# Attention scores as float32 products on four 32-row tiles of TensorE, with q kept twice and four score banks

## The edit

The split into halves, the pick matrices, the stacking products and their eight jobs in each batch are gone. Wq and Wk have their columns reordered once per layer so that head 8m + 4a + r lies in rows 32r + 16a of chunk m. q is copied out of PSUM twice, each time with a scale per row that is zero for the other head of the 32-row pair; k is copied once. Scores are float32 products with 32 rows, four heads at a time on four row tiles, each into a bank of its own. For the four score banks the misc banks go from two to one, and the two banks of the weighed v to the two halves of one, each half copied out by itself.

```diff
-    AT = dict(moments=0, aggregate=1, normalise=2, q2=0, k2=1, q3=2, k3=3, inT=4, back0=5, back1=5, q=6, k=7, v=9,
-              heads=9, q0=11, k0=11, q1=13, k1=13, out=15)
-    ORDER = (["q2", "q3", "yT", "back1", "q", "v", "q0", "q1", "out"],
-             ["k2", "k3", "cT", "back0", "k", "heads", "k0", "k1"])
+    AT = dict(moments=0, aggregate=1, normalise=2, yT=3, cT=4, q=5, back0=6, back1=7, k=8, v=9, heads=10, out=12)
+    ORDER = [job for job in AT if job not in ("moments", "aggregate", "normalise")]
...
-        high = {k: sb(k + "_high", [P, DT, S], F32R) for k in "qk"}
-        low = {k: sb(k + "_low", [P, DT, S], F32R) for k in "qk"}
-        stacked = {k: sb(k + "_stacked", [P, H // 2, S], F32R) for k in "qk"}
...
-        pick = {kind: sb("pick_%s_%s" % kind, [P, P // PAIR, P], F32R) for kind in COPIES}
+        q_of = [[sb(f"q{i}_half{a}", [P, DT, S]) for a in range(2)] for i in range(2)]
+        kT = [sb(f"kT{i}", [P, DT, S]) for i in range(2)]
+        own_half = sb("own_half", [P, 2])
...
-        p_s = [ps(f"scores{i}") for i in range(2)]
+        p_s = [ps(f"scores{i}") for i in range(QUAD)]
         p_t = [ps(f"probsT_ps{i}") for i in range(2)]
-        p_o = [ps(f"out{i}") for i in range(2)]
-        p_m = [ps(f"misc{i}") for i in range(2)]
+        p_o = ps("out")
+        p_m = ps("misc")
...
-                def stack(k, g, job, b, n):
...
-                    for i, pair in enumerate((2 * g, 2 * g + 1)):
-                        m, r = divmod(pair, P // PAIR)
-                        for half, kind in ((high[k], "high"), (low[k], "low")):
-                            last = pe.matmul(p_m[bank][:, i * S:(i + 1) * S], pick[k, kind][:, r, :], half[:, m, :],
-                                             start=kind == "high", stop=kind == "low")
...
-                def scores_of_two(b, par, h):
-
-                    if h % 4 == 0:
-                        n = b if h >= 8 else b - 1
-                        read(pe, f"q{h // 4}", n)
-                        read(pe, f"k{h // 4}", n)
-                    if h >= 2 or not fixed(b) or b:
+                def scores_of_quad(b, par, h):
+
+                    if h == 0:
+                        read(pe, "q", b - 1)
+                        read(pe, "k", b - 1)
+                    if h or not fixed(b) or b:
 
                         pe.wait_ge(max_done, b * H + h)
+                    m, a = divmod(h // QUAD, 2)
                     for t in range(QT):
                         at, keys = SPAN[t]
-                        for i in range(2):
-                            r = i * STACK
-                            last = pe.matmul(p_s[i][:, at:at + keys], stacked["q"][r:r + STACK, h // 2, t * P:(t + 1) * P],
-                                             stacked["k"][r:r + STACK, h // 2, 0:keys], start=True, stop=True)
+                        for r in range(QUAD):
+                            rows = slice(r * PAIR, (r + 1) * PAIR)
+                            last = pe.matmul(p_s[r][:, at:at + keys], q_of[par][a][rows, m, t * P:(t + 1) * P],
+                                             kT[par][rows, m, 0:keys], start=True, stop=True)
...
-                        if h < H and h % 2 == 0:
-                            scores_of_two(b, par, h)
+                        if h < H and h % QUAD == 0:
+                            scores_of_quad(b, par, h)
...
-                def copy_high(k, b):
-
-                    filled(act, k, b)
-                    act.activation(high[k][:], two_of(0 if k == "q" else 1), ACT.Copy,
-                                   scale=SCALE if k == "q" else 1.0).then_inc(high_done[k], 1)
+                def copy_q(b, par):
+
+                    filled(act, "q", b)
+                    for a in range(2):
+                        last = act.activation(q_of[par][a][:], two_of(), ACT.Copy, scale=own_half[:, a:a + 1])
+                    last.then_inc(bank_read, 1)
...
-                def copy_outT(b, o):
-
-                    act.wait_ge(pv_done, b * GROUPS + (o + 1) * 2)
+                def copy_outT(b, g):
+
+                    o, half = divmod(g, 2)
+                    act.wait_ge(pv_done, b * GROUPS + g + 1)
                     if not fixed(b) or b >= 1:
                         filled(act, f"back{o}", b)
-                    act.activation(outT[o][:].rearrange("p g s -> p (g s)"), p_o[o][:], ACT.Copy).then_inc(outT_done, 1)
-
-                def copy_stacked(job, b):
-                    filled(act, job, b)
-                    g = int(job[1])
-                    act.activation(stacked["q"][:, 2 * g:2 * g + 2, :], two_of(0), ACT.Copy).then_inc(bank_read[0], 1)
+                    act.activation(outT[o][:, half, :], p_o[:, half * S:(half + 1) * S], ACT.Copy).then_inc(outT_done, 1)
...
-                def copy_low(k, b):
-
-                    bank = 0 if k == "q" else 1
-                    dve.wait_ge(high_done[k], b + 2)
-                    dve.scalar_tensor_tensor(low[k][:], two_of(bank), SCALE if k == "q" else 1.0, high[k][:].bitcast(F32),
-                                             ALU.mult, ALU.subtract).then_inc(bank_read[bank], 1)
-
-                def copy_stacked(job, b):
-                    filled(dve, job, b)
-                    g = int(job[1])
-                    dve.tensor_copy(stacked["k"][:, 2 * g:2 * g + 2, :], two_of(1)).then_inc(bank_read[1], 1)
+                def copy_k(b, par):
+
+                    filled(dve, "k", b)
+                    dve.tensor_copy(kT[par][:], two_of()).then_inc(bank_read, 1)
...
-                            probs[:, h % RING, at:at + keys], p_s[h % 2][:, at:at + keys],
+                            probs[:, h % RING, at:at + keys], p_s[h % QUAD][:, at:at + keys],
...
+                dve.wait_ge(loaded_w, 4 * 16)
+                for i, k in enumerate("qk"):
+                    for c in range(DT):
+                        for m in range(DT):
+                            dve.tensor_copy(
+                                w[k][:, c, m * P:(m + 1) * P].rearrange("p (r a d) -> p a r d", a=2, d=DK),
+                                kT[i][:, c, m * P:(m + 1) * P].rearrange("p (a r d) -> p a r d", a=2, d=DK)
+                            ).then_inc(w_ordered, 1)
```

More of the change, by code:

```diff
@@ L236, in attention @@
         x_complete = sem("x_complete")
-        picks_zeroed = sem("picks_zeroed")
-        picked = sem("picked")
+        halves_added = sem("halves_added")
+        halves_marked = sem("halves_marked")
+        w_ordered = sem("w_ordered")
         stats_done = sem("stats_done")
@@ L244, in attention @@
         y_kept = sem("y_kept")
-        bank_filled = [sem(f"bank_filled{i}") for i in range(2)]
-        bank_read = [sem(f"bank_read{i}") for i in range(2)]
-        high_done = {k: sem(k + "_high_done") for k in "qk"}
+        bank_filled = sem("bank_filled")
+        bank_read = sem("bank_read")
         scores_done = sem("scores_done")
@@ L258, in attention, with jobs @@
         x_stored = [sem(f"x_stored{i}") for i in range(2)]
-        def jobs(bank, b):
-            return [j for j in ORDER[bank] if (0 <= b < B if j in OWN else 1 <= b if j in LATE else b < B - 1)]
+        def jobs(b):
+            return [j for j in ORDER if (1 <= b if j in LATE else b < B - 1)]
         def ahead(job, b):
-            bank = 0 if job in ORDER[0] else 1
             if fixed(b):
-                return bank, sum(len(jobs(bank, n)) for n in range(-1, b)) + jobs(bank, b).index(job)
-            n = len(ORDER[bank])
-            return bank, b * n + (len(jobs(bank, -1)) + len(jobs(bank, 0)) - n + ORDER[bank].index(job))
+                return sum(len(jobs(n)) for n in range(-1, b)) + jobs(b).index(job)
+            n = len(ORDER)
+            return b * n + (len(jobs(-1)) + len(jobs(0)) - n + ORDER.index(job))
         def filled(eng, job, b):
-            bank, n = ahead(job, b)
-            eng.wait_ge(bank_filled[bank], n + 1)
+            eng.wait_ge(bank_filled, ahead(job, b) + 1)
         def read(eng, job, b):
-            bank, n = ahead(job, b)
-            eng.wait_ge(bank_read[bank], n + 1)
+            eng.wait_ge(bank_read, ahead(job, b) + 1)
         def bank_free(pe, job, b):
-            bank, n = ahead(job, b)
+            n = ahead(job, b)
             if not fixed(n) or n:
-                pe.wait_ge(bank_read[bank], n)
+                pe.wait_ge(bank_read, n)
         def copied(eng, b, h):
@@ L310, in due @@
         def due(h, first, last):
-            return [job for job, at in AT.items() if at == h and not (first if job in LATE else last and job not in OWN)]
+            return [job for job, at in AT.items() if at == h and not (first if job in LATE else last)]
         def group_at(b, h, first):
@@ L322, in x_of, with two_of @@
             return sh.x[:, bass.ds(n * QT + t, 1), :].rearrange("p o c -> p (o c)")
-        def two_of(bank):
-            return p_m[bank][:].rearrange("p (c s) -> p c s", c=2)
+        def two_of():
```

(104 more changed lines are left out.)

46 lines of the change are left out of this document (13 added, 33 removed).

## The computation

```python
B, S, D, H, DK = 32, 256, 256, 16, 16

def cross_attention(y, ctx, Wq, Wk, Wv, Wo, extra):      # y: x normalised over its channels
    q = split_heads(y @ Wq.T)                            # B, H, S, DK
    k = split_heads(ctx @ Wk.T)
    v = split_heads(ctx @ Wv.T)
    scores = einsum('bhqd,bhkd->bhqk', q, k) / sqrt(DK) + extra
    p = softmax(scores, axis=-1)
    o = einsum('bhqk,bhkd->bhqd', p, v).transpose(0, 2, 1, 3).reshape(B, S, D)
    return o @ Wo.T

x = x + cross_attention(layernorm(x), ctx, *L0, causal_mask)
x = x + layer0_ffn(layernorm(x))
x = x + cross_attention(layernorm(x), ctx, *L1, bias)    # bias: B, H, S, S
x = x + layer1_ffn(layernorm(x))
```

## Baseline

| | before |
|---|---|
| time, median of 3 runs | 4256.4 us (4253.06 to 4260.6) |
| time of the profiled execution | 4265.31 us, span 4263.6 us |
| TensorE (PE) busy | 3389.8 us, 80% |
| TensorE weight load (PEld) busy | 2771.9 us, 65% |
| VectorE (DVE) busy | 2811.3 us, 66% |
| ScalarE (ACT) busy | 2157.3 us, 51% |
| mean granted clock of TensorE | 0.885 of full speed |

### Profiler output for the unedited kernel

The page is one execution under the profiler, slowest core; times in us unless marked ns, Lnnn a source line. Parts: engine busy times, 40 slices in busy tenths (PEclk is TensorE's granted clock), DMA queues, the critical chain, the costliest instruction groups (busy, mean ns, idle before and its releaser), DMA issues. The chain is left out here.

```text
span 4263.6 us, 85121 instructions
## 1 busy us (share of the span) xinstructions
PE 3389.8 (80%) x24298; PEld 2771.9 (65%) x24299; DVE 2811.3 (66%) x9877; ACT 2157.3 (51%) x4547; POOL 805.0 (19%) x949
## 2 busy tenths in 40 slices
PE   8888988986611699978888888886888884699991
PEld 6676766765500588856666666664777773488881
DVE  6766767777887544367777777776777756644445
ACT  5666666666500455556666666665433343344440
POOL 0000000002300311010000000001333322555550
PEclk9999999997555799989999999998999975699996
DMA  1000000000100223054444444443000012222227
GB/s 41 15 20 15 20 15 16 20 11 26 57 0 0 101 92 99 30 157 142 147 140 143 141 146 141 146 140 110 11 21 15 19 57 81 76 73 73 74 74 262
DMA packets 265627, 316.29 MB, mean 74 GB/s; under 512 B 20640, under 2 KB 241696, under 8 KB 264992
## 3 DMA queue, kind: packets, MB, share of 16 engines
q1 hardware_dynamic: 237584, 251.24, 18.6%
q0 software_dynamic: 19200, 52.45, 4.0%
q10 hardware_dynamic: 8592, 10.09, 0.7%
HBM read 252.24 MB, written 61.47 MB: 74 GB/s over the span
## 5 line engine op out<-in xcount | busy, mean ns | idle before, releaser
L610 ACT ACTIVATE att_probs<-att_probs,att_negmax 128x256 f32<-128x256 f32 (+1 forms) x2048 | 849.8, 473 | 625.2 <-DVE att_negmax L776 625.0
L537 PE MATMUL att_probsT_ps<-ident,att_probs 128*128 128x128 f32 x3584 | 584.7, 289 | 147.9 <-DVE att_probsT L787 81.5
L537 PEld LDWEIGHTS att_probsT_ps<-ident,att_probs 128*128 128x128 f32 x3584 | 402.2, 144 | 249.2 <-issue 65.8
L1779 DVE TENSOR_TENSOR ffn_hT_low<-ffn_h,ffn_hT_high 128x512 fp32r<-128x512 f32 x256 | 200.8, 788 | 327.9 <-ACT ffn_hT_high L1698 327.9
L1693 ACT ACTIVATE ffn_h<-ffn_h_ps,ffn_b 128x512 f32<-128x512 f32 x256 | 176.4, 689 | 439.1 <-PE ffn_h_ps L1640 438.8
L776 DVE CUSTOM_DVE_ANT_0 att_probs<-att_scores,att_bias 128x256 f32<-128x256 f32 x1024 | 374.5, 420 | 20.7 <-issue 20.5
L1651 PE MATMUL ffn_o_ps<-ffn_w_high,ffn_hT_high 128*128 128x256 f32 x1024 | 298.5, 292 | 84.5 <-DVE ffn_hT_low L1779 69.4
L398 POOL TENSOR_TENSOR att_vareps<-att_meanvar,eps 128x2 f32<-128x2 f32 x64 | 12.3, 192 | 1809.5 <-DVE att_meanvar L697 1809.5
L787 DVE COPY att_probsT<-att_probsT_ps 128x384 f32<-128x384 f32 (+1 forms) x512 | 316.6, 618 | 9.6 <-DVE att_stats L693 7.1
L776 DVE CUSTOM_DVE_ANT_0 att_probs<-att_scores,att_mask 128x128 f32<-128x128 f32 (+1 forms) x1024 | 307.2, 353 | 19.1 <-issue 19.0
L521 PE MATMUL att_scores<-att_k_stacked,att_q_stacked 64*128 64x256 f32 (+1 forms) x2048 | 258.0, 331 | 52.5 <-DVE att_negmax L776 52.3
(11 more groups left out here) (284 smaller groups left out, 8594.1 us busy)
## 6 DMA issues: line engine op xcount, KB each, us to landing
att_bias<-in_fside_Bx16xSxS SPq DMA_DIRECT2D x512, 256.0 KB, 2.8
att_ctx<-in_ctx SPq DMA_DIRECT2D x64, 256.0 KB, 3.0
ffn_raw_w<-in_L_ffn_w SPq DMA_DIRECT2D x16, 1024.0 KB, 6.6
combine_row<-rows_out SPq DMA_DIRECT2D x32, 512.0 KB, 10.9
x_res<-in_x SPq DMA_DIRECT2D x32, 256.0 KB, 2.9
rows_in<-L0rows_z SPq DMA_DIRECT2D x32, 256.0 KB, 2.1
rows_out<-ffn_o SPq DMA_DIRECT2D x16, 512.0 KB, 3.6
x_kept<-x_res SPq DMA_DIRECT2D x32, 256.0 KB, 2.9
```

The source lines that it names most:

```text
L537: last = pe.transpose(p_t[h % 2][:, to:to + P], probs[:, h % RING, at:at + P], sh.ident[:])
L610: last = act.activation(out, out, ACT.Exp, bias=negmax[:, h % RING, t:t + 1], scale=-1.0)
L1779: dve.tensor_tensor(hT["low"][:, f % HRING, :], h[:, f % 2, :], hT["high"][:, f % HRING, :].bitcast(F32), ALU.subtract).then_inc(h_low, 1)
```

## Forecast, written ahead of the run

The prediction took TensorE, with in-order pipeline waits, to bound both attentions. TensorE loses 6.3 us a batch, 2.6 is taken back, 3.7 kept in 64 batches: 4256 - 237 = 4020 us, range 3900 to 4180.

## On the chip

The edit cost 4.0% of the run time.

| | before | after |
|---|---|---|
| time, median | 4258.5 us (4253.06 to 4262.22) | 4428.7 us (4418.56 to 4431.88) |
| span of the profiled execution | 4263.6 us | 4426.0 us |
| mean granted clock of TensorE | 0.885 | 0.860 |

The kernel is slower: ratio 1.0397, 95% interval 1.0376 to 1.0418. The loss lies in the two attentions. The stage behind the first one starts at 1111.2 us instead of 1021.6 (+89.6), and the last product with v of the second starts at 3103.7 us instead of 2943.4 (+160.3 in all), so the first attention lost about 90 us (2.8 a batch) and the second about 71 (2.2 a batch). A batch of the second attention takes 36.8 us instead of 34.6 (from VectorE's first step on the scores of the first batch to that of the last).

A forecast was written before the change was run, and what follows sets the result against it.

The forecast's parts named there:

- TensorE's work binds both attentions: Both attentions: bound by TensorE plus in-order pipeline waits; TensorE busy 180 and 176 of 200 us.
- the batch must shorten because all three engines lose work: Each attention batch: TensorE, VectorE and ScalarE all fall, so the batch must shorten, but not by 6.3 us.
- The size of the removed work: Stacking in each batch: 32 products removed, weight loads alone 207 ns each, 6.6 us in all.
- TensorE's busy time at 24.4 us a batch: Second attention: TensorE falls by some 6.3 us a batch, from 30.7 to about 24.4 us.
- four row tiles overlap, 4.3 us a batch: Scores: if four row tiles overlap as four column tiles do, four quads take 4.3 us, against 4.0 us a batch now.
- The strongest counter-case named beforehand: Scores: float32 row tiles do not overlap, quads take 15 us a batch, kernel about 4540 us; slower given 0.11.
- VectorE and ScalarE lose 3.4 and 1.9 us a batch: Copies in each batch: VectorE falls from 25.9 to 22.5 us, ScalarE by 1.9 us to about 20.7.
- The clock: Both attentions: steady state read at a clock of 0.97, with no term for a change.
- 2.6 us a batch are given back to the single misc bank and to VectorE's pace: Each batch: VectorE nearly as binding, eight jobs share one misc bank and TensorE waits for copies; 2.6 us taken back.
- 3.7 us shorter: Net gain kept in each of 64 attention batches: 3.7 us, 237 us in all.
- the 6.3 us that the prediction took off TensorE: Each batch: stacking products gone and quads at 4.3 us, so TensorE's work falls by some 6.3 us.

## Review

### Why the prediction was wrong

The forecast was 4020 us, range 3900 to 4180; measured were 4428.7 us, slower by 170 us instead of faster by 237.

**The main cause.** The work did leave the engines, but the kernel did not run at the pace of any engine's work. In the changed kernel each group of four heads' scores is issued at the start of the slot in which VectorE needs it, behind all that stands in TensorE's queue for the slot before. For heads 4 to 7 these are the transposes of the freshly normalised input, which the change hangs on slot 3 (before, on slot 4, behind the scores of that slot), and the products with v. VectorE waits for the scores (119 us of 600 in the second attention, 24 before; more than half of it before head 4), TensorE waits for VectorE (65 us for the copies of the transposed probabilities, 29 before), and TensorE, idle for up to 3.1 us there, goes to half clock and does the next products in nearly twice the time. Issuing the same four-head scores one slot earlier, nothing else changed, gave 4230.4 us: 198 us back, more than the whole loss. Hanging the input transposes and the jobs behind them one slot later, with the scores left where they were, gave 4306.6 us, 122 us back.

This explains the loss, not the whole distance to the forecast. With the scores early the kernel is 28 us faster than before, and with idle products put into TensorE's gaps as well, at a clock of 0.98 and 1.00, it takes 4209.5 us, some 190 us above the forecast. What holds it there stays open.

**That TensorE's work binds both attentions, and that the batch must shorten because all three engines lose work: wrong, and the step that failed most.** It was read from TensorE 90 and 88% busy. A share of that size holds modelled ends and work done in time that would otherwise be waiting. With 24 of the 32 stacking products a batch taken out of the kernel before, and nothing else, the time fell by 33 us, not by the 184 us that 24 products at 0.12 us in 64 batches are. In the second attention TensorE's waits grew from 71 to 102 us in 600 and the clock fell from 0.97 to 0.95. Most of the stacking was done in time that brought nothing when it was freed.

**The size of the removed work: too large.** The prediction priced 32 stacking products by the duration of their weight loads, 0.207 us each, 6.6 us a batch. Those loads overlap with the products. In the timeline of the kernel before, the second product of a burst starts 0.20 us after the first and the later ones 0.12 us after each other, and the whole burst of eight holds TensorE for 1.13 us, until the products with v start:

```profile
506.68 0.36 PE L461 MATMUL att_misc<-att_q_high,att_pick_q_high 128*128 128x256 f32 x1
507.12 0.28 PE L461 MATMUL att_misc<-att_q_low,att_pick_q_low 128*128 128x256 f32 x1
507.24 0.28 PE L461 MATMUL att_misc<-att_k_high,att_pick_k_high 128*128 128x256 f32 x1
507.36 0.28 PE L461 MATMUL att_misc<-att_k_low,att_pick_k_low 128*128 128x256 f32 x1
```

A burst of four holds it for 0.65 us in the median. Four bursts of four and two of eight are some 4.9 us a batch.

The Trainium skill, page "TensorE: Matmul & The Clock Gate", section "Part 2: What happens when you issue a matmul", says that the load of the next weights runs while the current product does. By that rule a price by load durations counts overlapped time, and the trace agrees: a load is recorded with 0.207 us and the products follow one another every 0.12 us.

The forecast had TensorE's busy time at 24.4 us a batch of the second attention. It was 29.3 us, against 30.5 before. With the gaps filled and the clock at 1.00 it was 30.0 us, of which seven filling products of 0.47 us are 3.3. So by this estimate the changed work is 26.7 us at full clock, a saving of 3.8 us and not 6.3, and the slow clock ate 2.6 us of it.

**That four row tiles overlap, 4.3 us a batch: right.** It was carried over from four column tiles (1.07 us for sixteen records) without a row on row tiles. The next work of TensorE starts 1.07 us after a quad of full length, 4.3 us a batch for four of them; a quad's busy time was 1.15 us. One float32 product of full height takes 0.47 us (four of them, two records each, take 1.89 us in a projection), which would be 3.8 us for eight. The strongest counter-case named beforehand, row tiles that run one after the other, with 4540 us, did not happen; the time went up for another reason. The Trainium skill, page "TensorE: Matmul & The Clock Gate", section "Part 3: Packing small matmuls — row/col tiling", gives a speedup of 3.07 for four row tiles with 512 columns. Here, with float32 and 256 columns, 3.8 / 1.07 is 3.5, and the measurement decides.

**That VectorE and ScalarE lose 3.4 and 1.9 us a batch: right in size, of no use.** In the second attention VectorE's busy time fell from 25.7 to 22.6 us a batch and ScalarE's from 22.5 to 20.6, while the batch went from 34.6 to 36.8 us.

**The clock: no term for it, and it moved.** The prediction reads 0.97 and prices everything at it. It fell to 0.89 and 0.92. With seven idle products a batch put into the gaps, and the scores left where they were, it was 1.00, and the kernel took 4311.3 us: 117 of the 170 us came back by that alone. That is hardly a second cause beside the order: with the scores issued early, filling the remaining gaps brought only 15 to 21 us more (4209.5). The gaps come mostly from the order, and the clock turns a gap of 3 us into further lost time: after it the granted clock was 0.50 for 5 us, and the same four-head scores took 2.09 us instead of 1.15. The Trainium skill, page "TensorE: Matmul & The Clock Gate", section "HAM oscillation — how this bites in real kernels", names the pattern: a wait between two bursts of products puts the engine back to half rate, and the next burst starts slow. The trace agrees.

**That 2.6 us a batch are given back to the single misc bank and to VectorE's pace: a loss of this kind was named, and far undersized.** The batches did not get 3.7 us shorter but 2.2 to 2.8 us longer. Against the 6.3 us that the prediction took off TensorE, 8.5 to 9.1 us a batch were given back, and against the 3.8 us of the estimate above 6.0 to 6.6. The place of the scores in TensorE's queue was not among the reasons named. How much of the loss is the single bank alone (the one PSUM bank through which the input transposes and the projections now pass, two before) is not settled. It is not needed for the loss of the changed kernel, since 4230.4 us are reached with one misc bank. It can matter all the same: with float32 scores for two heads at a time, the kernel with one misc bank took 4459.1 us, with the jobs one slot later 4401.5, and with two misc banks, two banks for v and the slots of before 4255.0. Of these 204 us, 58 are the slots' and 147 belong to three things that were not parted.

### What to carry to other kernels

In a kernel whose engines run in program order and hand a unit of work round, a busy share near 90% is no proof that removed work comes off the time: see first who waits for whom at each slot, and take out a little of the work alone to see what it is worth. When a producer is changed to deliver larger portions, issue each portion ahead of the unrelated work in the same queue, before its consumer needs it: here that one move was worth 198 us of 4429. When jobs are given new slots, see what stands ahead of the work that the next engine waits for. Work that fills TensorE's gaps also holds its clock, so a change that removes it has to be priced at the clock the new gaps will leave.

### What the runs showed of the hardware

- The clock fell after short gaps: with the scores issued early, two idle stretches of 1.06 and 0.74 us, within 2.5 us, were followed by a quad of 1.98 us instead of 1.15. The granted clock was 1.00 from 2400 to 2405.5 us and 0.57 from 2406 to 2410. The timeline of that kernel, PE alone:

```profile
2404.66 0.66 PE L514 MATMUL att_probsT_ps<-ident,att_probs 128*128 128x128 f32 x4 [1.06 <-DVE att_probsT L745]
2406.05 1.98 PE L498 MATMUL att_scores<-att_kT,att_q_half 32*128 32x256 f32 x16 [0.74 <-DVE att_negmax L734]
2407.96 1.11 PE L514 MATMUL att_probsT_ps<-ident,att_probs 128*128 128x128 f32 x4
```

- Adding work made the kernel faster: seven float32 products a batch, in 62 of the 64 batches, took 117 us off. The clock in the attentions went from 0.89 and 0.92 to 1.00.
- Eight float32 products of 32 rows and 256 columns on four row tiles hold TensorE for 1.07 us until its next work starts; eight with 128 rows and 32 columns of weights on four column tiles hold it for 1.00 us.
